# Windowed attention with batch norm: attention products one or two pairs later in four buffers, statistics of y merged by strips

## The diff under test

Every step of TensorE now sums k and v of pair u-2 (it was u-1), multiplies numerators of u-3 (u-2), turns the result of u-4 (u-2), projects the output of u-5 (u-3), and y is copied out for u-6 (u-4). Projection, turning of q and the scaling of k stay where they were. `tok` (q, k, v) and `q_sb` have four buffers for two, and `att_t` two for one. Statistics of y go to a buffer for four strips at fixed addresses; after every fourth strip VectorE merges it to one mean and one variance in `body_y`. The end then joins four such values for each image, where before one instruction for each image went over all its statistics.

```diff
-        stat_y = until_params.enter_context(nc.sbuf_tensor("stat_y", [C, LAST * STAT], F32))
+        body_y = until_params.enter_context(nc.sbuf_tensor("body_y", [C, 4 * B * 2], F32))
...
-            tok = sb_("tok", [128, 2, TG, ROW])
+            SLOTS_B = 4
+            tok = sb_("tok", [128, SLOTS_B, TG, ROW])
...
-            q_sb = sb_("q_sb", [QR, 2, TOK])
+            q_sb = sb_("q_sb", [QR, SLOTS_B, TOK])
...
-            att_t = sb_("att_t", [128, TG, C])
+            att_t = sb_("att_t", [128, 2, TG, C])
...
+            stat_y = sb_("stat_y", [C, XS * PAIRS * STAT])
+            mv_y = sb_("mv_y", [C, 2])
...
+            SUMS, NUMS, TURN = 2, 3, 4
+            PROJ = TURN + 1
+            DONE = PROJ + 1
...
                 def copy_q(u, slot, first):
                     act.wait_ge(qt_ready, u + 1)
                     if not first:
-                        act.wait_ge(num_ready, u - 1)
+                        act.wait_ge(num_ready, u - (SLOTS_B - 1))
...
                 def copy_tok(u, slot, first):
                     if not first:
-                        act.wait_ge(g_ready, u - 1)
+                        act.wait_ge(g_ready, u - (SLOTS_B - 1))
...
-                    if inside_(at, 3):
-                        copy_att(u - 3, at == 3)
+                    if inside_(at, TURN + 1):
+                        copy_att(u - (TURN + 1), at == TURN + 1)
...
                     if not first:
-                        pe.wait_ge(att_copied, u - 1)
+                        pe.wait_ge(att_copied, u - (TURN - 1))
...
-                def turn(u):
+                def turn(u, slot):
 
                     pe.wait_ge(scaled, u + 1)
-                    pe.wait_ge(q_copied, u + 1)
...
-                    if inside_(at, 2):
-                        numerators(u - 2, j % 2, at == 2)
-                    if inside_(at, 1):
-                        kv_sums(u - 1, (j - 1) % 2)
-                    if inside_(at, 3):
+                    if inside_(at, NUMS):
+                        numerators(u - NUMS, (j - NUMS) % SLOTS_B, at == NUMS)
+                    if inside_(at, SUMS):
+                        kv_sums(u - SUMS, (j - SUMS) % SLOTS_B)
+                    if inside_(at, PROJ):
                         if between is not None:
-                            pe.wait_ge(y_copied, u - 3)
+                            pe.wait_ge(y_copied, u - PROJ)
                             between()
-                        project_y(u - 3, at == 3)
-                    if inside_(at, 2):
-                        if at is None or at - 2 < LAST - 1:
-                            pe.wait_ge(q_copied, u)
-                        turn(u - 2)
+                        project_y(u - PROJ, at == PROJ)
+                    if inside_(at, TURN):
+                        pe.wait_ge(q_copied, u if inside_(at, 1) else LAST)
+                        turn(u - TURN, (j - TURN) % 2)
...
-                    v.bn_stats(stat_y[:, bass.ds((n * PAIRS + e) * STAT, STAT)], ys[:, k % 2, e * 512:(e + 1) * 512]
-                               ).then_inc(y_counted, 1)
+                    at = (k * PAIRS + e) * STAT
+                    v.bn_stats(stat_y[:, at:at + STAT], ys[:, k % 2, e * 512:(e + 1) * 512]).then_inc(y_counted, 1)
+
+                def merge_y(n):
+
+                    dve.wait_ge(y_counted, (n + 1) * PAIRS)
+                    dve.sem_inc(y_turn, 1)
+                    v.bn_aggr(mv_y[:], stat_y[:]).then_inc(y_merged, 1)
+                    dve.wait_ge(y_merged, n // XS + 1)
+                    dve.sem_inc(y_turn, 1)
+                    v.tensor_copy(body_y[:, bass.ds(n // XS * 2, 2)], mv_y[:]).then_inc(y_kept, 1)
...
-                    if inside_(at, 2):
-                        scale(u - 2, at == 2)
+                    if inside_(at, NUMS):
+                        scale(u - NUMS, (j - NUMS) % 2, at is not None and at - NUMS < 2)
...
-                    if inside_(at, 1):
-                        window_sums(u - 1)
+                    if inside_(at, SUMS):
+                        window_sums(u - SUMS)
...
-                for b in range(B):
-                    last = v.bn_aggr(mv[:, b, :], stat_y[:, b * 128 * STAT:(b + 1) * 128 * STAT])
-                link(last)
-                v.tensor_copy(mean_y[:], mv[:, :, 0])
-                link(v.tensor_copy(var_y[:], mv[:, :, 1]))
+                means_, vars_y = (body_y[:].rearrange("p (b m t) -> p t b m", b=B, t=2)[:, t] for t in range(2))
+                link(v.tensor_reduce(mean_y[:], means_, AX.X, ALU.add))
+                link(v.tensor_scalar(mean_y[:], mean_y[:], 0.25, None, ALU.mult))
+                tt(dev_y[:], means_, mean_y[:].unsqueeze(2).to_broadcast([C, B, 4]), ALU.subtract)
+                tt(dev_y[:], dev_y[:], dev_y[:], ALU.mult)
+                tt(dev_y[:], dev_y[:], vars_y, ALU.add)
+                link(v.tensor_reduce(var_y[:], dev_y[:], AX.X, ALU.add))
+                link(v.tensor_scalar(var_y[:], var_y[:], 0.25, None, ALU.mult))
```

More of the change, by code:

```diff
@@ L445, in wt_attention_kernel @@
             xy_summed, pool_turn = sem_("xy_summed"), sem_("pool_turn")
+            y_turn, y_merged, y_kept = sem_("y_turn"), sem_("y_merged"), sem_("y_kept")
             block = ph.enter_context(nc.Block())
@@ L590, in step @@
                     u = n * PAIRS + j
-                    if inside_(at, 3):
-                        copy_att(u - 3, at == 3)
+                    if inside_(at, TURN + 1):
+                        copy_att(u - (TURN + 1), at == TURN + 1)
                     if inside_(at, 1):
[L594 to L597, removed]
+                        roots(u - 1, (j - 1) % SLOTS_B)
+                    if inside_(at, DONE):
+                        nn, kk = (n, k) if j >= DONE else (n - 1, (k - 1) % XS)
+                        copy_y(u - DONE, nn, (j - DONE) % PAIRS, kk % 2, at is not None and at - DONE < 2 * PAIRS)
                     if inside_(at, 1):
-                        copy_q(u - 1, (j - 1) % 2, at is not None and at - 1 < 2)
+                        copy_q(u - 1, (j - 1) % SLOTS_B, at is not None and at - 1 < SLOTS_B)
                     if inside_(at, 0):
                         squares(u, at == 0)
-                        copy_tok(u, j % 2, at is not None and at < 2)
+                        copy_tok(u, j % SLOTS_B, at is not None and at < SLOTS_B)
                     if j % 2 == 0 and inside_(at, -PAIRS) and (at is None or at < LAST - PAIRS):
@@ L620, in _ @@
             def _(pool):
-                for slot in range(2):
+                for slot in range(SLOTS_B):
                     nc.gpsimd.memset(tok[:, slot, :, PART + C:2 * PART], 1.0).then_inc(ones_set, 1)
@@ L695, in project_y @@
                     mm(ps_y, wp_sb[:], att[:], start=True, stop=True).then_inc(y_ready, 1)
-                def turn(u):
+                def turn(u, slot):
                     pe.wait_ge(scaled, u + 1)
-                    pe.wait_ge(q_copied, u + 1)
                     for g in range(TG):
-                        last = nc.tensor.transpose(ps_t[0:C, g * 128:(g + 1) * 128], att_t[:, g, :], ident_sb[:])
+                        last = nc.tensor.transpose(ps_t[0:C, g * 128:(g + 1) * 128], att_t[:, slot, g, :], ident_sb[:])
                     last.then_inc(turned, 1)
@@ L712, in step @@
                     if inside_(at, 1):
-                        turn_q(u - 1, (j - 1) % 2, at is not None and at - 1 < 2)
+                        turn_q(u - 1, (j - 1) % SLOTS_B, at is not None and at - 1 < TURN)
                     if inside_(at, 0):
                         project(u, j % 2, range(TG - 1, TG)).then_inc(qkv_ready, 1)
-                    if inside_(at, 2):
-                        numerators(u - 2, j % 2, at == 2)
-                    if inside_(at, 1):
-                        kv_sums(u - 1, (j - 1) % 2)
-                    if inside_(at, 3):
+                    if inside_(at, NUMS):
[3 more added lines that the diff above has]
+                    if inside_(at, PROJ):
                         if between is not None:
-                            pe.wait_ge(y_copied, u - 3)
+                            pe.wait_ge(y_copied, u - PROJ)
                             between()
-                        project_y(u - 3, at == 3)
-                    if inside_(at, 2):
-                        if at is None or at - 2 < LAST - 1:
-                            pe.wait_ge(q_copied, u)
-                        turn(u - 2)
+                        project_y(u - PROJ, at == PROJ)
+                    if inside_(at, TURN):
+                        pe.wait_ge(q_copied, u if inside_(at, 1) else LAST)
+                        turn(u - TURN, (j - TURN) % 2)
                 pe.wait_ge(w_in, 80)
                 pe.wait_ge(w_split, 1)
-                pe.wait_ge(ones_set, 4)
+                pe.wait_ge(ones_set, 2 * SLOTS_B)
                 FOLD = STRIPS_IMG - XS
@@ L770, in _, with scale @@
                 v = nc.vector
-                def scale(u, first):
```

(26 more changed lines are left out.)

## What the kernel has to compute

```python
def _L0_conv_ref(x, w_qkv, w_proj, gamma, beta):     # called with _gn(x)
    qkv = jnp.einsum('oc,bchw->bohw', w_qkv, x)
    ...                                              # 16 x 16 windows, 8 heads of 12 channels
    q = _l2norm(q).transpose(0, 1, 3, 2)
    k = _l2norm(k)
    ksum = k.sum(axis=-1) + EPS
    tailor = 1.0 / (ws * ws + jnp.einsum('bhnc,bhc->bhn', q, ksum))
    kv = jnp.einsum('bhmn,bhcn->bhmc', k, v)
    attn = jnp.einsum('bhnm,bhmc->bhcn', q, kv)
    attn = attn + v.sum(axis=-1, keepdims=True)
    attn = attn * tailor[:, :, None, :]
    ...                                              # back to B, C, H, W as out
    y = jnp.einsum('oc,bchw->bohw', w_proj, out)
    mean = y.mean(axis=(0, 2, 3), keepdims=True)
    var = y.var(axis=(0, 2, 3), keepdims=True)
    y = (y - mean) * jax.lax.rsqrt(var + BN_EPS)
    return y * gamma[None, :, None, None] + beta[None, :, None, None]

x = x + _L0_conv_ref(_gn(x), ...)
x = x + _L1_conv_ref(_gn(x), ...)                    # wavelet convolution, not touched
```

## The kernel as it stood

| what | value |
|---|---|
| time, median of 3 (lowest to highest) | 11057.21 us (11053.29 to 11059.47) |
| profiled execution: its own time, its span | 11061.64 us, 11059.8 us |
| TensorE matmul (PE) busy | 10538.7 us, 95% |
| VectorE (DVE) busy | 9242.7 us, 84% |
| ScalarE (ACT) busy | 7168.6 us, 65% |
| GpSimd (POOL) busy | 3679.7 us, 33% |
| granted clock of TensorE, mean | 0.992 |

### Profiler output for the unedited kernel

The page is one execution under the profiler, slowest core; times in us unless marked ns, Lnnn a source line. Parts: engine busy times, 40 slices in busy tenths (PEclk is TensorE's granted clock), DMA queues, the critical chain, the costliest instruction groups (busy, mean ns, idle before and its releaser), DMA issues. The chain is left out here.

```text
span 11059.8 us, 205333 instructions
## 1 busy us (share of the span) xinstructions
PE 10538.7 (95%) x66084; PEld 8946.0 (81%) x66084; DVE 9242.7 (84%) x16479; ACT 7168.6 (65%) x11852; POOL 3679.7 (33%) x3715
## 2 busy tenths in 40 slices
PE   4999999999999999999969999999999999999999
PEld 4888888888888888888858888888888888888887
DVE  6989989899998999988867777777777777777777
ACT  4777777777777777778735555555555555555554
POOL 3444444444444444444322222222222222222222
PEclk9999999999999999999979999999999999999999
DMA  5323333232333333322257777677777767767775
GB/s 185 133 92 126 109 109 126 92 130 95 126 114 104 114 103 115 126 81 74 69 124 154 155 156 154 154 152 155 156 157 157 155 153 156 155 153 154 152 156 125
DMA packets 1162861, 1453.43 MB, mean 131 GB/s; under 512 B 215391, under 2 KB 1125023, under 8 KB 1125279
## 3 DMA queue, kind: packets, MB, share of 16 engines
q1 hardware_dynamic: 1161055, 1442.80, 51.6%
q10 hardware_dynamic: 1376, 6.13, 0.1%
HBM read 1040.11 MB, written 408.56 MB: 131 GB/s over the span
## 5 line engine op out<-in xcount | busy, mean ns | idle before, releaser
L1292 PE MATMUL ps_w<-zb,mat 128*128 128x512 f32 x4800 | 1925.6, 401 | 8.6
L1293 PE MATMUL ps_w<-zb,mat 128*128 128x512 f32 x4800 | 1906.4, 397 | 0.0
L1294 PE MATMUL ps_w<-zb,mat 128*128 128x512 f32 x4800 | 1904.9, 397 | 0.0
L634 POOL CAST xn_hi<-xs 96x512 fp32r<-96x512 f32 x1024 | 840.7, 821 | 3112.3 <-PE ps_qkv L659 2261.1
L1438 DVE SCALAR_TENSOR_TENSOR ob<-ps_w,prm,x 64x512 f32<-64x512 f32 x1920 | 1440.5, 750 | 515.6 <-PE ps_w L1344 476.8
L1243 ACT ACTIVATE z<-x,prm 64x384 f32<-64x384 f32 (+1 forms) x3072 | 1814.0, 662 | 58.8 <-DVE x L1369 51.1
L1185 POOL CAST mat<-raw 128x1280 fp32r<-128x1280 f32 (+1 forms) x288 | 464.7, 1631 | 3947.6 <-DMA raw<-vec 2351.3
L657 PE MATMUL ps_qkv<-wqkv_hi,xn_hi 96*128 96x288 f32 x4096 | 1388.9, 339 | 38.2 <-POOL xn_lo L636 19.9
L636 POOL TENSOR_TENSOR xn_lo<-xs,xn_hi 96x512 fp32r<-96x512 f32 x1024 | 1363.4, 1331 | 81.8
L658 PE MATMUL ps_qkv<-wqkv_lo,xn_hi 96*128 96x288 f32 x4096 | 1214.1, 296 | 0.0
L659 PE MATMUL ps_qkv<-wqkv_hi,xn_lo 96*128 96x288 f32 x4096 | 1211.8, 296 | 0.0
(11 more groups left out here) (196 smaller groups left out, 24154.1 us busy)
## 6 DMA issues: line engine op xcount, KB each, us to landing
xst<-in_x SPq DMA_DIRECT2D x96, 2048.0 KB, 13.8
xs<-in_x SPq DMA_DIRECT2D x128, 1536.0 KB, 8.9
y_scratch<-ys SPq DMA_DIRECT2D x128, 1536.0 KB, 9.5
out<-ob SPq DMA_DIRECT2D x768, 208.0 KB
xb<-in_x SPq DMA_DIRECT2D x576, 256.0 KB
yb<-y_scratch SPq DMA_DIRECT2D x576, 256.0 KB
raw<-vec SPq DMA_DIRECT2D x192, 320.0 KB, 4.2
raw<-vec SPq DMA_DIRECT2D x384, 160.0 KB, 3.9
```

The costliest lines, as they stand in the source:

```text
L1292: mm(out_, w[HI], xx[HI], start=start, stop=False)
L1293: mm(out_, w[HI], xx[LO], start=False, stop=False)
L1294: return mm(out_, w[LO], xx[HI], start=False, stop=stop)
```

## Forecast, written ahead of the run

TensorE and VectorE were taken as close to full together, with VectorE's own work remaining once TensorE's wait went. Gains of 120 + 31 + 26 less 25 gave 152 us: 10,905 us forecast, range 10,810 to 11,000 us.

## Measured

The kernel now needs 1.6% less time.

| | before | after |
|---|---|---|
| time, median (lowest to highest) | 11055.25 us (11044.07 to 11059.47) | 10875.62 us (10870.48 to 10892.27) |
| ratio, 95% interval | | 0.9843 (0.9828 to 0.9857) |
| span of the profiled execution | 11059.8 us | 10872.8 us |
| granted clock of TensorE, mean | 0.992 | 0.991 |

The kernel became 180 us faster, 1.57%.

A forecast was written before the change was run, and what follows sets the result against it.

The forecast's parts named there:

- The merges: On VectorE: 32 merges of about 1.0 us each count against the gain, some 20 us of them where VectorE is the limit.
- the later turn: Attention stage: the turn two steps behind the scaling lets TensorE run ahead when VectorE has a long step; no size given.
- this one wait: TensorE's idle time is nearly all sums over k and v waiting for VectorE's scaling of k, 123.4 us of 4,000.
- The rival: VectorE is already the limit, so merges and later release of strip buffers decide: about 11,085 us; chance of slower 0.05.
- The strips with statistics of x: In 672 of 1,024 pairs, VectorE's work stays: 5.14 us a pair, 0.18 us less each, a gain of about 120 us.
- The folding strips: In the 224 folding pairs, 5.10 us a pair falls to about 4.96, a gain of 31 us.
- The end: At the kernel's end, eight aggregations, 28.0 us, leave the path for seven tiny instructions: about 26 us less.
- drain: At the end, draining a longer pipeline costs about 5 us.

## Review

### Why the prediction was right, and which terms were off

**The main cause.** The kernel became faster because TensorE's sums of k and v, moved from pair u-1 to pair u-2, no longer wait for VectorE to scale k of that pair. In 4,000 us of the attention stage this wait was 123.4 us before, in 283 of some 758 pairs, and after it does not occur. The proof is by parts, all with the new buffers and statistics and with VectorE's statistics at the same pairs: the old order took 1.0072 of the time before, the turn one step later alone 1.0055, the sums one step later alone 0.9862, both together 0.9843. (The merges alone stood elsewhere: at the fourth pair of a strip in the first three, at the sixth in the last.) The numerators moved along with the sums; that it is the sums that count is read from the wait, 164.1 and 160.6 us in 4,000 with them in place, none with them a step later. Moving the sums is worth 0.021 of the time, about 230 us, with or without the turn; the turn is worth 0.0017 to 0.0019, about 20 us, which the intervals (about 0.0015 to each side) don't separate from nothing. I had written that the later turn lets TensorE run ahead when VectorE has a long step, and gave it no term. By the traces it takes 0.33 us from an ordinary strip with statistics of x (one without a merge or a loop turn) once the sums are moved (39.74 to 39.41 us), some 28 us over 84 strips, and nothing while they stay (42.00 and 41.99 us).

**The direction and the sum held.** I forecast 10,905 us, 152 us less, for a wait that ends and a VectorE that stays near its limit. Measured were 10,875.6 us, 180 us less. That TensorE's idle time was nearly all this one wait was too strong: it was 123.4 of 159.4 us, with 16.3 and 15.2 us of two others. The rival, that VectorE is the limit and the merges decide (11,085 us), did not come, but the parts that it was made of are real: with the merged statistics and four buffers in the old order the kernel took 11,123.8 us, 79 us more than before on the same chip.

**The strips with statistics of x: right in size, by luck, as two errors nearly cancel.** I took 5.14 us a pair as VectorE's limit, out of its busy 5.02 us and short gaps, and a gain of 120 us. Measured are 5.12 us a pair (3437.6 us over 671) and 150 us. (Of the 30 us between the gains, 18 come from the kernel before, which took 5.35 us a pair there and not 5.32, and 12 from the changed one.) But an ordinary strip runs at 39.4 us for eight pairs, 4.93 us each, with TensorE busy for all of it and VectorE for 38.67 us: TensorE sets the pace, not VectorE. The step that failed was to take 5.02 us busy as the least time of VectorE's work. Instructions that follow each other without a wait overlap a little (after, a reduction begins at 2977.32 us while the statistics ahead of it end at 2977.41 us), and a wait breaks that overlap, so that more of each counts as busy time. Summed over the strips with statistics of x, the two reciprocals and the masking of the sums together add 0.12 us less to VectorE's busy time of a pair than before, the scaling of k and the products of x and y 0.05 us less, and the merges 0.05 us more. When the gaps closed the same instructions, with the merges on top, came to 467.86 us of busy time for 96 pairs where they had been 480.25. TensorE's side has the same effect: of the 0.32 us that an ordinary pair lost, 0.20 are the wait and the rest is busy time of TensorE. Over 84 strips a gain of 2.56 us each (41.97 to 39.41 us, means over strips without a merge or a loop turn) would be 215 us. Two things took some 64 us of it back:

- 21 merges at about 1.5 us (a pair of 6.82 us where 5.12 is usual), some 32 us.
- The turn of VectorE's and ScalarE's hardware loop every 32 pairs. The strip with it took 43.80 us on average, 4.4 us more than an ordinary one; before it was 44.79 us, 2.8 us more. That is 1.6 us for each of 20, some 32 us. A likely reason, which no run tests, is that TensorE used to be behind at that point and had slack, and now runs into the stop. The timeline of the kernel after, at such a place, first ScalarE, then VectorE, then TensorE (start, duration, engine, instruction, and in brackets the idle time ahead of it):

```profile
2909.83 0.59 ACT L559 ACTIVATE att<-ps_t 96x512 f32<-96x512 f32 x1 [3.26 <-issue]
2910.32 0.24 ACT L564 ACTIVATE tok<-ss 128x64 f32<-128x64 f32 x1
```

```profile
2910.89 0.35 DVE L796 RECIPROCAL rk<-tok 128x32 f32<-128x32 f32 x1 [2.29 <-ACT tok L564]
```

```profile
2910.70 0.85 PE L676 MATMUL ps_t<-ident_sb,tok 128*104 128x128 f32 x4 [2.00 <-ACT tok L564]
```

ScalarE stands still for 3.26 us with nothing that the profile shows to wait for, and VectorE (2.29 us) and TensorE (2.00 us) wait for the roots that it takes then.

That the loop's turn holds the engine is read from its place, at every 32nd pair and only where a loop begins or turns; no run changed the loop, so its cause inside the sequencer stays open.

**The merges: the term that was mis-sized.** I priced each at the 1.0 us of its aggregation, and counted 20 us for those that land where VectorE is full. The aggregation did take 1.02 us. But a wait for it, a copy of 0.55 us on average to an address from a register, and another broken overlap follow, and VectorE is held for 1.92 us in the strips with statistics of x, for 1.25 to 1.35 us in nearly all others. Without the merges (left out of the computation) the kernel took 10,827.6 us, 0.9809 of the time before against 0.9843, 38 us less by the ratios and 48 by the medians. Of the 52 us between the two profiled spans, 39.8 us lie in the strips with statistics of x, 1.9 us for each of the 21 merges there (1.5 us in the strip of the merge, the rest at loop turns, whose strips took 43.36 us in place of 43.80); the other 11 cost nothing in sum (folding strips 1138.7 us with merges and 1140.8 without, last image 639.4 and 638.1), and 15 us lie behind the last pair, where kernels with the same end differ by up to 19 us. So the forecast had the right place, full strips alone, and half of the price. In the old order, with the same merged statistics, the strips with statistics of x took 60 us more than in the kernel before, 2.9 us for each merge, so the added steps absorb about a third of such a long VectorE step. In the folding strips the old order lost 29 us by seven merges, but there the merge also met the pair in which the statistics of x are folded, and in the changed kernel it does not.

**The folding strips: forecast at -31 us, measured -14.7.** I divided matmuls by time over 100 us, got 5.10 us a pair, and took what lies over 4.96 us for the same wait. That reading was wrong: ordinary pairs there took 4.93 us before already, and four pairs of the 32 took 6.3 to 7.5 us, those in which the statistics of x are folded and the output projection stands behind that, and the one after. One of the four fell (6.52 to 4.74 us), three stayed (7.1, 6.25 and 6.24 us), and a merge came on top. A mean over a window mixes a few long steps with many at the floor.

**The end: forecast -26 us and +5 us of drain, measured -23.5 together.** Eight aggregations of 3.6 us, 28.0 us in all, left a path with nothing beside them. This step was right in direction and about in size: the part behind the last square sums took 5549.9 us before and 5507 to 5526 us in the seven kernels with the short end, a scatter of 19 us that the 23.5 carries too.

### What to carry to other kernels

When one engine waits a little in many steps for another that is almost as full, move the consumer a whole step later and give it the buffers, and judge the gain by the pace of an undisturbed step of the stage, not by either engine's busy time for a step, which falls by itself once the waits go. Look at the period of each single step before dividing by a window: it parts the wait of ordinary steps, which more depth removes, from the few long steps, which it only softens. And when a pipeline distance becomes odd, see which periodic work moved onto which step, since a pair of passes that meet on the wrong one can cost more than the step that was moved.

### What the runs showed of the hardware

GpSimd and VectorE held each other up for most of an instruction. In the last pair of a strip, in a run that had moved the products of x and y there, VectorE's scaling of k began at 5114.33 us, 0.16 us after a GpSimd subtraction that ended at 5115.44 us; it ended 0.41 us behind that, after 1.52 us in place of 0.56. The next GpSimd subtraction began at 5116.40 us during VectorE's product, which ended at 5117.40 us, and took 2.11 us in place of 1.27, that is, it ended 1.11 us behind it. The Trainium skill says in "SBUF — State Buffer", section "Who interferes with whom", that the two engines share a pair of ports with an exclusive lock, that a VectorE instruction with two inputs in SBUF contends there with a GpSimd instruction that reads SBUF, and that the order of issue decides who is blocked. The trace agrees: both delayed instructions ended about 0.15 us less than their usual length behind the other engine's end, so they did most of their work after it and not beside it. The price was not small: with the turn in the step of its numerators and the products on this pair the kernel took 0.9961 of the time before, with the products kept off it 0.9862, about 109 us between them, 0.85 us for each of 128 strips.

Busy time of the same instructions is no constant. VectorE's 96 pairs with statistics of x came to 480.25 us before and 467.86 us after, though the latter hold three aggregations and copies more.
